# A loop over turns of six channels, written out over all 96 channels

### Which function is being tuned?

```python
def _L0_conv_ref(x, base_w, base_b, base_scale, wconv_w, wscale):
    cur = x
    for i in range(3):
        co = haar2d(cur)                      # (B, C, 4, h, w)
        cur = co[:, :, 0]
        flat = dwconv(co.reshape(B, C * 4, h, w), wconv_w[i]) * wscale[i]
        level_coeffs.append(flat.reshape(B, C, 4, h, w))
    next_ll = zeros
    for i in reversed(range(3)):
        next_ll = ihaar2d(level_coeffs[i].at[:, :, 0].add(next_ll))
    return dwconv(x, base_w) * base_scale + base_b + next_ll
# _gn: mean and variance over groups of 96 / 32 = 3 channels
return x + _L0_conv_ref(_gn(x), ...)
```

### What does the change do?

The loops of all five instruction streams are replaced by Python loops over the 96 channels, so that each engine's program holds every channel in a row. Semaphore values, addresses in device memory and the column of the bias become constants. The instructions on data and their order are the same.

```diff
-        def at(per, i, k, const=0):
-            return i * (per * SLOTS) + (per * k + const)
+        def at(per, ch, const=0):
+            return per * ch + const
...
-            def held(value):
-                return value if isinstance(value, int) else sp.compute_val(value)
-            def held_address(elements, size):
-                place = held(elements)
-                held(place * size)
-                return place
...
-            def x_place(i, k):
-                return held_address((i * SLOTS + k) * (H * W), 4)
+            def x_place(ch):
+                return ch * (H * W)
...
-            turn(0)
-            with sp.Fori(1, TURNS - 1) as i:
-                turn(i)
-            turn(TURNS - 1)
+            for ch in range(C):
+                if not past_end(ch + 1):
+                    load_tw(ch + 1)
+                store = ch > 0
+                load = store and not past_end(ch + 5)
...
-            with pool.Fori(1, TURNS - 1) as i:
...
-                                              scale=0.25 / (S_X * S_W), bias=bias[0:P, bass.ds(i * SLOTS + k, 1)])
+                                              scale=0.25 / (S_X * S_W), bias=bias[0:P, ch:ch + 1])
...
-            with act.Fori(1, TURNS - 1) as i:
...
-            with dve.Fori(1, TURNS - 1) as i:
...
-                pe.wait_ge(tw_in[k % 2], (i * 3 + (k // 2) + 1) * (16 * TWN))
+                pe.wait_ge(tw_in[ch % 2], (ch // 2 + 1) * (16 * TWN))
...
-            def turn(i):
-                for k in range(SLOTS):
-                    period(i, k)
-
-            turn(0)
-            with pe.Fori(1, TURNS - 1) as i:
-                turn(i)
-            turn(TURNS - 1)
-            outer_1(TURNS, -1)
+            for ch in range(C):
+                period(ch)
+
+            outer_1(C - 1)
```

More of the change, by code:

```diff
@@ L28, in build @@
     SLOTS = 6
-    TURNS = C // SLOTS
     FREE = R * W
@@ L144, in build, with past_end, group_of, pair @@
         block = ctx.enter_context(nc.Block())
-        def at(per, i, k, const=0):
-            return i * (per * SLOTS) + (per * k + const)
+        def at(per, ch, const=0):
+            return per * ch + const
         def wait(eng, s, value):
-            if not isinstance(value, int) or value > 0:
+            if value > 0:
                 eng.wait_ge(s, value)
[L154 to L161, removed]
+        def past_end(ch):
+            return ch >= C
+        def group_of(ch):
+            return ch // GC
         def bank_view(bank, rows, cols):
             return bank[:, 0:rows * cols].rearrange("p (r w) -> p r w", r=rows)
-        def pair(k, v):
-            return (UNITS * k + v) % 2
+        def pair(ch, v):
+            return (UNITS * ch + v) % 2
         S_OF = {"h1a": 0, "h1b": 1, "t0": 0, "t1": 1, "h2": 0, "t2": 1, "t3": 0, "t4": 1, "t5": 0, "t6": 1}
@@ L175, in _, with load_part, store_part, load_tw @@
         def _(sp):
-            def held(value):
-                return value if isinstance(value, int) else sp.compute_val(value)
-            def held_address(elements, size):
-                place = held(elements)
-                held(place * size)
-                return place
[L184 to L187, removed]
             def plane(t, place, q):
                 return bass.AP(t.tensor, place + q * PART, [[FREE, RB], [C * H * W, B], [1, PART]])
-            def x_place(i, k):
-                return held_address((i * SLOTS + k) * (H * W), 4)
-            def load_part(i, k, q, place):
-                s = k % SLOTS
-                wait_held(stored[q], (i * SLOTS + k - SLOTS + 1) * 16)
+            def x_place(ch):
+                return ch * (H * W)
+            def load_part(ch, q, place):
+                s = ch % SLOTS
+                wait(sp, stored[q], (ch - SLOTS + 1) * 16)
                 sp.dma_start(X[0:P, s, q * PART:(q + 1) * PART], plane(x, place, q)).then_inc(x_in[s], 16)
-            def store_part(i, k, q, place):
-                s = k % SLOTS
-                wait_held(xadd_done, at(PARTS, i, k, q + 1))
+            def store_part(ch, q, place):
+                s = ch % SLOTS
+                wait(sp, xadd_done, at(PARTS, ch, q + 1))
                 sp.dma_start(plane(out, place, q), X[0:P, s, q * PART:(q + 1) * PART]).then_inc(stored[q], 16)
[L206 to L211, removed]
+            def load_tw(ch):
+                b = ch % 2
+                place = [ch * (32 * n) for n in (PX, PXE)]
+                wait(sp, o_done, at(UNITS, ch, -UNITS))
                 for r2 in range(4):
@@ L220, in half_tile @@
                     sp.dma_start(tile[64 * half:64 * half + 64, b, row * 48:row * 48 + n], src).then_inc(tw_in[b], 16)
-                wait_held(l2_done, at(1, i, k, -1))
+                wait(sp, l2_done, at(1, ch, -1))
                 for half in range(2):
                     half_tile(TW2, 2, half, 0)
-                wait_held(l1_done, at(1, i, k, -1))
+                wait(sp, l1_done, at(1, ch, -1))
                 for half in range(2):
@@ L239, in _ @@
             sp.dma_start(bias[:, :], base_b.partition_broadcast(128)).then_inc(consts_in, 16)
-            for k in range(GC):
+            for ch in range(GC):
                 for q in range(PARTS):
-                    load_part(0, k, q, x_place(0, k))
+                    load_part(ch, q, x_place(ch))
             sp.wait_ge(spread[0], 1)
@@ L251, in _ @@
             sp.wait_ge(pads_clear, 9)
-            load_tw(0, 0)
-            for k in range(GC, SLOTS):
+            load_tw(0)
+            for ch in range(GC, SLOTS):
                 for q in range(PARTS):
-                    load_part(0, k, q, x_place(0, k))
-            def turn(i):
-                for k in range(SLOTS):
[L260 to L270, removed]
-            turn(0)
-            with sp.Fori(1, TURNS - 1) as i:
-                turn(i)
-            turn(TURNS - 1)
+                    load_part(ch, q, x_place(ch))
+            for ch in range(C):
[3 more added lines that the diff above has]
+                load = store and not past_end(ch + 5)
+                out_place = x_place(ch - 1) if store else 0
+                in_place = x_place(ch + 5) if load else 0
+                for q in range(PARTS + 1):
+                    if store and q < PARTS:
+                        store_part(ch - 1, q, out_place)
+                    if load and q > 0:
+                        load_part(ch + 5, q - 1, in_place)
             for q in range(PARTS):
-                store_part(TURNS, -1, q, x_place(TURNS, -1))
+                store_part(C - 1, q, x_place(C - 1))
             for q in range(PARTS):
@@ L289, in _, with n1_add @@
                 nc.gpsimd.memset(t[:, :, :], 0.0).then_inc(pads_clear, 1)
-            def n1_add(i, k):
-                wait(pool, n1_evac, at(1, i, k, 1))
+            def n1_add(ch):
+                wait(pool, n1_evac, at(1, ch, 1))
                 v = N1[0:P, :].rearrange("p (r two c d) -> p r two c d", two=2, c=QC, d=2)
@@ L297, in n1_add, with x_add @@
                 op.then_inc(n1_ready, 1)
-            def x_add(i, k):
-                wait(pool, n1_ready, at(1, i, k, 1))
-                wait(pool, fin, at(UNITS, i, k, UNITS))
+            def x_add(ch):
+                wait(pool, n1_ready, at(1, ch, 1))
+                wait(pool, fin, at(UNITS, ch, UNITS))
                 for q in range(PARTS):
-                    v = X[0:P, k % SLOTS, q * PART:(q + 1) * PART].rearrange(
+                    v = X[0:P, ch % SLOTS, q * PART:(q + 1) * PART].rearrange(
                         "p (r two c d) -> p r two c d", two=2, c=HC, d=2)
@@ L310, in x_add @@
                     op.then_inc(xadd_done, 1)
[L312 to L316, removed]
-            turn(0)
-            with pool.Fori(1, TURNS - 1) as i:
-                turn(i)
-            turn(TURNS - 1)
-            n1_add(TURNS, -1)
-            x_add(TURNS, -1)
+            for ch in range(C):
+                if ch > 0:
+                    n1_add(ch - 1)
+                    x_add(ch - 1)
+            n1_add(C - 1)
+            x_add(C - 1)
         @block.scalar
@@ L347, in _, with normalise, n2_out @@
             NORM_GROUPS = (2, 4, NG)
-            def normalise(i, k, n):
-                wait(act, gn_ready, group_of(i, k) + 1)
-                wait(act, t_full, at(NG, i, k - 1, NORM_GROUPS[n]))
+            def normalise(ch, n):
+                wait(act, gn_ready, group_of(ch) + 1)
+                wait(act, t_full, at(NG, ch - 1, NORM_GROUPS[n]))
                 j0, j1 = NORM[n]
-                src = X[0:P, k % SLOTS, :].rearrange("p (r j c) -> p j r c", r=R, c=16)[:, j0:j1, :, :]
+                src = X[0:P, ch % SLOTS, :].rearrange("p (r j c) -> p j r c", r=R, c=16)[:, j0:j1, :, :]
                 dst = XN[0:P, j0 * 256:j1 * 256].rearrange("p (j r c) -> p j r c", r=R, c=16)
                 nc.scalar.activation(dst, src, ACT.Identity, scale=RG[0:P, 0:1], bias=NB[0:P, 0:1]).then_inc(norm_done, 1)
-            def n2_out(i, k):
```

(276 more changed lines are left out.)

114 lines of the change are left out of this document (47 added, 67 removed).

### What did one profiled run look like?

How to read it: one execution, slowest core, us unless ns; L and a number is a source line. 1 busy time by engine, 2 the same in 40 slices (tenths; PEclk the granted TensorE clock), 3 DMA queues, 4 the chain that set the end, 5 groups by cost and what they waited for, 6 DMA issues and landing times.

```text
span 2121.4 us, 99805 instructions
## 1 busy us (share of the span) xinstructions
PE 1842.7 (87%) x41696; PEld 1675.0 (79%) x41696; DVE 1512.7 (71%) x3294; ACT 967.1 (46%) x1669; POOL 993.9 (47%) x974
## 2 busy tenths in 40 slices
PE   0289998989989899897989989899898989989996
PEld 0178887878878788787878878788787878878886
DVE  9387876767767678676777767678676868767763
ACT  1244454545545445454545545444454545545542
POOL 5034553535444445353535444445353535545445
PEclk9999999999999999999999999999999999999998
DMA  6556666665656566565665656566565666666643
GB/s 178 173 153 192 186 179 175 180 190 159 190 157 187 153 190 180 165 176 161 182 188 156 195 152 186 159 190 179 170 188 161 188 175 173 180 174 178 189 124 100
DMA packets 148219, 366.59 MB, mean 173 GB/s; under 512 B 24608, under 2 KB 61472, under 8 KB 147488
## 3 DMA queue, kind: packets, MB, share of 16 engines
q1 hardware_dynamic: 147776, 360.00, 59.5%
HBM read 194.56 MB, written 165.35 MB: 170 GB/s over the span
## 4 chain that ended last, share of the span: by engine, by line
PE 49%; issue 15%; DVE 13%; DMA 11%; POOL 6%; ACT 3%; SPq 3%; ACTq 0%; DVEq 0%; POOLq 0%
PE O L650 27%; PE A L650 10%; PE S L643 9%; DMA out<-X 7%; POOL X L309 4%; DVE X L544 3%; DVE ST L480 3%; DMA X<-in_x 2%; DMA table<-X 2%; DVE XL L521 2%; POOL N L296 2%; DVE XL L528 1%; ACT XH L338 1%; ACT N L371 1%; SPq L199 1%
## 5 line engine op out<-in xcount | busy, mean ns | idle before, releaser
L650 PE MATMUL O<-TW,XH 64*128 64x96 f16 (+3 forms) x16128 | 1084.5, 218 | 74.7 <-issue 56.9
L650 PEld LDWEIGHTS O<-TW,XH 64*128 64x128 f16 (+1 forms) x16128 | 790.7, 96 | 159.3 <-issue 123.6
L650 PE MATMUL O<-TW,XL 64*128 64x96 f16 (+3 forms) x8064 | 839.8, 218 | 47.5 <-issue 47.5
L309 POOL TENSOR_TENSOR X<-X,N 112x448 f32<-112x448 f32 x768 | 769.6, 1043 | 14.3 <-POOL N L296 13.4
L296 POOL TENSOR_TENSOR N<-N 112x448 f32<-112x448 f32 x192 | 194.9, 1036 | 1108.3 <-ACT N L371 1108.3
L650 PEld LDWEIGHTS O<-TW,XL 64*128 64x128 f16 (+1 forms) x8064 | 527.5, 96 | 51.0 <-issue 50.7
L544 DVE SCALAR_TENSOR_TENSOR X<-O,X 112x448 f32<-112x448 f32 (+2 forms) x960 | 509.2, 572 | 43.3 <-PE O L650 39.2
L332 ACT ACTIVATE XH<-S 128x448 f16<-128x448 f32 x672 | 335.0, 543 | 364.1 <-PE S L643 289.7
L480 DVE BATCH_NORM_STATS2 ST<-X 112x6 f32<-112x448 f32 x768 | 438.1, 614 | 33.4 <-DMA X<-in_x 33.1
L521 DVE TENSOR_TENSOR XL<-S,XH 128x448 f16<-128x448 f32 x672 | 393.8, 618 | 76.1 <-ACT XH L332 67.8
L643 PE MATMUL S<-ident,XN 112*128 112x112 f32 x2688 | 341.3, 265 | 78.9 <-DVE XL L528 58.3
(11 more groups left out here) (56 smaller groups left out, 505.3 us busy)
## 6 DMA issues: line engine op xcount, KB each, us to landing
X<-in_x SPq DMA_DIRECT2D x384, 392.0 KB
out<-X SPq DMA_DIRECT2D x384, 392.0 KB
TW<-table SPq DMA_DIRECT2D x384, 72.0 KB
TW<-table SPq DMA_DIRECT2D x384, 30.0 KB
table<-X SPq DMA_DIRECT2D x2, 4032.0 KB, 20.1
table<-EA SPq DMA_DIRECT2D x1, 2880.0 KB, 15.6
XN<-in_wconv_w SPq DMA_DIRECT2D x1, 112.5 KB, 2.2
ident<-in_ident SPq DMA_DIRECT2D x1, 49.0 KB, 1.8
```

The lines of the kernel that those rows point to most:

```text
L309: op = nc.gpsimd.tensor_tensor(v[:, :, a, :, :], v[:, :, a, :, :], n, ALU.add)
L650: op = nc.tensor.matmul(bank, lhs, rhs, start=not begun[0], stop=True, skip_group_check=True)
```

### How fast was the old version?

| What | Value |
|---|---|
| median of 3 runs | 2127.27 us (2124.82 to 2127.78) |
| profiled execution: its time, its span | 2123.19 us, 2121.4 us |
| instructions executed | 99,805 |
| TensorE matmul busy | 1842.7 us (87%) |
| TensorE weight load busy | 1675.0 us (79%) |
| VectorE busy | 1512.7 us (71%) |
| ScalarE, GpSimd busy | 967.1 us (46%), 993.9 us (47%) |
| mean granted clock of TensorE | 0.967 |
| share of the last chain: TensorE, "issue" | 49%, 15% |
| instruction queue q8 | 361 packets, 5.91 MB |
| other transfers, queue q1 | 360.00 MB, 59.5% of 16 engines |

### What was expected?

TensorE, busy for 87% of the span, was taken as the bound. From 2127 us, 161 us less (all jumps) gives 1966 and 130 us less (first turn's pace) 1997; 1975 us was taken between, range 1955 to 2003 us.

### Faster or slower?

The edit saved 4.7% of the run time.

The changed kernel takes 2024.05 us (median of four runs, 2021.16 to 2031.03), the kernel before 2126.05 us (2123.76 to 2127.78): a ratio of 0.9526, 95% interval 0.9497 to 0.9554, or 102 us less. The forecast was 1975 us with a range of 1955 to 2003 us: the right direction, but half again too much.

What follows compares the result with a forecast made beforehand.

Steps and rivals of the forecast that it cites:

- The price of a jump: TensorE's jump back of the loop: about 12.4 us each, some 9 us standing still, the rest a slow start after it.
- The one turn read, 128.1 us: One loop turn of six channels, from TensorE's stop at 979.49 us to that at 1107.60 us.
- six times 19.28 us: Six channels inside a loop turn at the pace of one channel read there: 115.7 us.
- That there are 13 jumps and that all of their cost lies on the path: All jumps back of the loop go: 13 x 12.4 = 161 us saved, all on the path that sets the end.
- That written-out code is free of such stops: First turn, already written out: five channels in 98.42 us, 19.68 us each, without a stop of microseconds.
- The low end of the forecast's gain, 130 us: Every channel at the first turn's pace: 13 x (128.1 - 118.1) = 130 us gained, giving 1997 us.
- To count nothing for register arithmetic: Address arithmetic in registers goes, but TensorE's operands were constant already, so no gain was counted.
- The rival, that fetching fresh code stops TensorE in every channel: A 3.84 us stop in each of 96 channels, less 161 us saved: about 2335 us; slower had chance 0.03.
- That the loop's body was fetched anew in every turn: Instruction queues: body already fetched in every turn, so written-out instructions should cost the same transfers.
- The 59 bytes an instruction: The instruction queues' 5.91 MB for each executed instruction, the ground for saying the body was fetched every turn.

### Why was the prediction right in direction and wrong in size?

The main cause of the gain is as forecast: TensorE's jump back to the start of its loop. With TensorE's program alone written out the kernel took 2036.41 us, 87 of the 102 us; with everything else written out and TensorE's loop kept it took 2115.38 us, and TensorE's matmuls on the convolution still stood 102.3 us without a wait. The mechanism, which the prediction left open, is that TensorE's next instructions are not there after a jump: it stands still twice, for 7.8 us on average in each of 13 turns, 101 us in sum. In each of these 26 stops one packet of 256 instructions lands on TensorE's instruction queue, 1.3 to 1.9 us before the stop ends: first the block that the jump leads into, then the block behind it. With the loop's start moved by 96 instructions the second stop of each pair went from its place, and the step across the jump fell by 3.8 us; with the transfers of data cut to about a quarter the pair shrank to 6.0 us. Neither changes what is computed after the jump. The Trainium skill, "Runtime: NRT & Kernel Launch", section "Instruction fetch mechanics", says it in this way: "A taken branch whose target isn't in the current 2-page window forces a DMA fetch of the target page before execution can continue". The traces agree, with two stops of some 4 us each where the Trainium skill speaks of one fetch.

Point by point:

- The price of a jump, forecast as 12.4 us from the difference between one turn of 128.1 us and six channels of 19.28 us, was the step that failed; it measures 9.0 us (8.2 us by the turns without a jump of the kernel with a loop body of twelve channels). Both numbers in the difference were bad samples. The one turn read, 128.1 us, was among the longest; the mean over 13 turns is 126.5 us, so 1.6 x 13 = 21 us were never there. And six channels are not six times 19.28 us: in every group of three one channel takes about 20 us, and a turn without a jump takes 117.5 us and not 115.7; that is 24 us more.
- That there are 13 jumps and that all of their cost lies on the path was right. 13 x 9.0 = 117 us would have come if written-out channels ran as the loop's did.
- That written-out code is free of such stops was right for stops of 4 us and wrong for short ones. Six channels take 118.8 us in the changed kernel against 117.5 us of the loop's only turn without a jump, and 16 us go back (6 us against the 118.3 us of eight such turns with a loop body of twelve). All 34 waits of its matmuls that no other engine explains stand at the end of a block of 256 instructions, and with the transfers of data cut to about a quarter six channels took 117.3 us: the short stops are late instructions too, held up by the transfers of data. The first turn, written out in the kernel before, had shown this pace: its 19.68 us a channel, read over five channels, was a better guess of the 19.8 us that came than the 19.28 us from within the loop, to which the forecast leaned. That it came so near is in part luck: it is a sample of five channels.
- The sum as it should have stood: 13 x (126.5 - 118.8) = 100 us, from means over whole turns. The low end of the forecast's gain, 130 us, had the pace of the first turn nearly right (118.1 us for six channels) and still failed by the turn of 128.1 us, which it shared.
- To count nothing for register arithmetic was near enough, though its own cost was not measured: with a loop body of twelve channels, which keeps the registers in 84 channels and removes 7 jumps, the kernel took 2074.7 us, 48.8 us less than the kernel before.
- The rival, that fetching fresh code stops TensorE in every channel, was rightly priced low: the longest such stop in the changed kernel is 2.13 us, and those of 0.6 us or more sum to 21.9 us and not to hundreds. Its cause was the right one all the same: at the jump, too, TensorE waits for code, and in straight code most of it comes in time.
- That the loop's body was fetched anew in every turn was right. The 59 bytes an instruction behind it set TensorE's instruction queue against the instructions of all engines; set against TensorE's own it is 64, 256 instructions to a packet of 16,384 bytes.

### What carries over to other kernels?

An engine that runs thousands of short instructions in a loop pays at each jump back: here some 9 us for TensorE's body of some 5,200 weight loads and matmuls, which is 7% of a turn; the other engines' jumps, together with their register arithmetic, are worth at most the 12 us that are missing when TensorE alone is written out, and the run with those four written out did not show them clear of its noise. Writing out the busiest engine alone gets most of it, and a body twice as long gets half. Price such a loop by the mean turn over the whole trace and by whole turns without a jump, not by one turn and one channel. And look at the packets of the instruction queue: when an engine's unexplained stops all end the same short time after one has landed, they are waits for instructions, whatever the source line says.

### What did the runs show of the hardware that was not expected?

- Each jump stopped TensorE twice: the first time for 4.1 us on average, then, after 11 matmuls, for 3.7 us. The second is the end of the block of 256 instructions that the jump leads into. Moving the loop's start by 96 instructions put that end 161 instructions further on and took the stop away or cut it to at most 1.6 us, so where a loop begins in its program is worth 50 us at the jumps here, of which 22 us were lost again elsewhere in the turn.
- Straight code is not always fetched in time. With DMA busy for 0.66 of the time, TensorE's matmuls stood 21 us in short stops between 345 and 1875 us, all at block ends; with DMA busy for 0.18, 1.6 us. The Trainium skill, "Runtime: NRT & Kernel Launch", section "Instruction fetch mechanics", calls the cost of crossing from one block of instructions to the next "mostly hidden"; the traces agree, with these 21 us as the part that is not hidden.
- After the stops the clock is low: the 20 us with a jump have a granted clock of 0.74, the same stretch of the changed kernel 1.00. By the loop's own turn without a jump, a jump costs 9.0 us where the two stops are 7.8 us; the 1.2 us between fit the slower matmuls after it, but were not measured apart.
